# Cross-attention over a raw, feature-major context: the turns, the key norm and the softmax sums placed elsewhere

**Profiler page.** The page is one execution under the profiler, slowest core; times in us unless marked ns, Lnnn a source line. Parts: engine busy times, 40 slices in busy tenths (PEclk is TensorE's granted clock), DMA queues, the critical chain, the costliest instruction groups (busy, mean ns, idle before and its releaser), DMA issues. The chain is left out here.

```text
span 2018.5 us, 33904 instructions
## 1 busy us (share of the span) xinstructions
PE 1843.3 (91%) x10010; PEld 1513.9 (75%) x10010; DVE 1601.7 (79%) x2790; ACT 1225.7 (61%) x2259; POOL 559.9 (28%) x388
## 2 busy tenths in 40 slices
PE   5978999999999999999999999999698756999995
PEld 4757777777777777777777777777485446999994
DVE  6758888898798988988889889878574856888863
ACT  3436666666676666766766767666452425777751
POOL 3022423334234232342342423412003731000003
PEclk9989999999999999999999999999798977999996
DMA  4621111111111111111111111010552026666632
GB/s 157 269 74 36 40 49 56 40 40 47 53 47 38 38 57 48 43 42 58 45 38 40 55 48 46 22 32 11 197 199 99 1 100 214 210 214 204 219 119 73
DMA packets 158260, 172.49 MB, mean 85 GB/s; under 512 B 13528, under 2 KB 124912, under 8 KB 158192
## 3 DMA queue, kind: packets, MB, share of 16 engines
q1 hardware_dynamic: 156656, 167.44, 25.6%
q0 software_dynamic: 1536, 4.20, 0.6%
HBM read 127.04 MB, written 44.56 MB: 85 GB/s over the span
## 5 line engine op out<-in xcount | busy, mean ns | idle before, releaser
L590 POOL TENSOR_TENSOR cl<-nrm,ch 128x255 fp32r<-128x255 f32 (+1 forms) x208 | 308.8, 1487 | 577.0 <-DVE ch L762 577.0
L688 ACT ACTIVATE s<-score 128x512 f32<-128x512 f32 (+1 forms) x416 | 248.4, 597 | 352.2 <-PE score L127 352.1
L721 DVE TENSOR_TENSOR s<-s,most 128x512 f32<-128x512 f32 (+1 forms) x416 | 321.9, 774 | 69.4 <-ACT most L664 69.4
L727 DVE TENSOR_TENSOR pl<-s,ph 128x512 fp32r<-128x512 f32 (+1 forms) x416 | 357.7, 860 | 0.7 <-ACT ph L670 0.7
L125 PE MATMUL acc<-ph,cl 128*128 128x512 f32 (+1 forms) x832 | 342.3, 411 | 1.4 <-DVE pl L727 1.4
L125 PE MATMUL score<-qsh,tl 128*128 128x512 f32 (+1 forms) x832 | 339.0, 407 | 0.8 <-DVE tl L756 0.8
L127 PE MATMUL score<-qsh,th 128*128 128x512 f32 (+1 forms) x832 | 326.7, 393 | 0.0
L126 PE MATMUL score<-qsl,th 128*128 128x512 f32 (+1 forms) x832 | 326.6, 393 | 0.0
L127 PE MATMUL acc<-ph,ch 128*128 128x512 f32 (+1 forms) x832 | 326.0, 392 | 0.0
L126 PE MATMUL acc<-pl,ch 128*128 128x512 f32 (+1 forms) x832 | 325.6, 391 | 0.0
L739 DVE TENSOR_TENSOR top<-top,s 128x512 f32<-128x512 f32 (+1 forms) x352 | 250.2, 711 | 19.4 <-ACT s L688 19.3
(11 more groups left out here) (257 smaller groups left out, 3456.6 us busy)
## 6 DMA issues: line engine op xcount, KB each, us to landing
raw<-in_ctx_in SPq DMA_DIRECT2D x192, 128.0 KB, 2.0
wr<-in_W SPq DMA_DIRECT2D x45, 512.0 KB, 4.8
queries_scratch<-stage SPq DMA_DIRECT2D x32, 512.0 KB, 3.5
qr<-queries_scratch SPq DMA_DIRECT2D x64, 256.0 KB, 3.3
outputs_scratch<-o SPq DMA_DIRECT2D x64, 256.0 KB, 2.4
at<-outputs_scratch SPq DMA_DIRECT2D x16, 1024.0 KB, 7.6
wr<-in_Wg SPq DMA_DIRECT2D x15, 1024.0 KB, 7.1
wr<-in_Wl SPq DMA_DIRECT2D x15, 1024.0 KB, 5.7
```

What stands on the lines that cost most here:

```text
L590: pool.tensor_tensor(cl[0:rows(t), t, 1:DIM], nrm[0:rows(t), t, 1:DIM], ch[0:rows(t), t, 1:DIM].bitcast(F32), ALU.subtract).then_inc(r_low, 1)
L688: act.activation(s[0:n, u, t, :], score[0:n, slot(0, u, t) % 2, :], ACT.Copy).then_inc(copied, 1)
L721: v.tensor_tensor(s[0:n, u, t, :], s[0:n, u, t, :], most[0:n, u, :], ALU.subtract).then_inc(shifted, 1)
L727: v.tensor_tensor(pl[0:n, ring(t), :], s[0:n, u, t, :], ph[0:n, ring(t), :].bitcast(F32), ALU.subtract).then_inc(p_low, 1)
```

**Timings so far.**

- time, median of 3 runs: 2017.91 us (2017.11 to 2163.83)
- profiled execution: its own time, its span: 2020.24 us, 2018.5 us
- TensorE matmuls busy: 1843.3 us, 91% of the span
- VectorE busy: 1601.7 us, 79%
- ScalarE busy: 1225.7 us, 61%
- GpSimd busy: 559.9 us, 28%
- mean granted TensorE clock: 0.961
- read, written in HBM: 127.04 MB, 44.56 MB

**Task.**

```python
def _L0_xattn_ref(x, context, Wq, Wkv, Wo, ln_g, ln_b):
    ...
    ctx = _layernorm(context, ln_g, ln_b)
    q = x @ Wq
    kv = ctx @ Wkv
    k, v = jnp.split(kv, 2, axis=-1)
    ...
    sim = jnp.einsum('bhid,bhjd->bhij', q, k) * scale
    attn = jax.nn.softmax(sim, axis=-1)
    out = jnp.einsum('bhij,bhjd->bhid', attn, v)
    out = out.transpose(0, 2, 1, 3).reshape(B, Nq, INNER)
    return out @ Wo
...
x = x + _L0_xattn_ref(_layernorm(x, axis=-1), ctx_1024, ...)
```

**Patch.** The context is also handed over with its features on partitions (`turned`), raw; the splitting for the score works on that, and `turn` is gone. The mean of the norm goes into the key weights, which are multiplied by the gain and centred over the features before the queries are made; the scale per key, `rstd`, is applied when the score is copied from PSUM, from a copy `rnow`. The normalised rows with keys on partitions stay, for the weighted sum. The maximum is subtracted straight from PSUM. The attended context is stored as it is, by one copy on ScalarE, sums and all; `project_out` loads the sums, inverts them, brings the inverses to one row per head, spreads them with two matmuls for each half of a pair, and multiplies them in behind the value weights. Its input buffer has three halves in place of four.

```diff
+    def load_turned(self, sp, turned_in, turned_last, n, g, arrived):
+
+        if g < GROUPS - 1:
+            sp.dma_start(self.turned[:, TG * g:TG * (g + 1)],
+                         turned_in[bass.ds(n, 1), :, TG * g:TG * (g + 1)].rearrange("a p t c k -> p (a t) c k")
+                         ).then_inc(arrived, 16)
+        else:
+            sp.dma_start(self.turned[:, KT - 1, :, 0:LAST],
+                         turned_last[bass.ds(n, 1)].rearrange("a p c k -> p (a c) k")).then_inc(arrived, 16)
...
+                v.wait_ge(row_in, 16)
+                v.tensor_tensor(wk[:, :, :], wk[:, :, :], gain_row[:, :].unsqueeze(1).broadcast_to([P, PAIRS, DIM]),
+                                ALU.mult).then_inc(wk_scaled, 1)
+                v.wait_ge(wk_scaled, 1)
+                v.tensor_reduce(wk_sum[:, :], wk[:, :, :], AX_X, ALU.add).then_inc(wk_summed, 1)
+                v.wait_ge(wk_summed, 1)
+                v.tensor_scalar(wk_mean[:, :], wk_sum[:, :], 1.0 / DIM, None, ALU.mult).then_inc(wk_meaned, 1)
+                v.wait_ge(wk_meaned, 1)
+                v.tensor_tensor(wk[:, :, :], wk[:, :, :], wk_mean[:, :].unsqueeze(2).broadcast_to([P, PAIRS, DIM]),
+                                ALU.subtract).then_inc(wk_centred, 1)
...
-                    take(act, lambda o, i, g: act.activation(o, i, ACT.Copy, scale=g), p, 0, k_act)
+                    take(act, lambda o, i: act.activation(o, i, ACT.Copy), p, 0, k_act)
...
+                    for n, g in later(k.groups(at_turned)):
+                        wait(sp, t_low, tile(n - 1, min(TG * (g + 1), KT)))
+                        cx.load_turned(sp, turned_in, turned_last, n, g, turned_arrived[g])
...
-                    for n, t in k.context(at_turn):
-                        wait(pe, c_norm, tile(n - 1, t) + 1)
-                        wait(pe, t_low, tile(n, t))
-                        for c in range(DC):
-                            m = pe.transpose(turn[:, c, 0:rows(t)], nrm[0:rows(t), t, c * P:(c + 1) * P],
-                                             ident[0:rows(t), 0:rows(t)])
-                        m.then_inc(c_turn, 1)
...
-                            wait(pe, scaled, DC * (unit(r, u) - 1))
+                            wait(pe, drained, unit(r, u) - 1)
...
+                            m = pe.transpose(misc[:, u, q, :], top[:, q * P:(q + 1) * P], ident[:, :])
                         m.then_inc(top_turned, 1)
...
-                        along_partitions(pe, top_col_s, top_spread)
-                    if (f := k.unit(KT + LAG + 1)):
                         r, u = f
-                        pe.wait_ge(sum_row, unit(r, u) + 1)
-                        ahead = unit(r, u) + 2
-                        pe.wait_ge(top_row, min(ahead, UNITS) if isinstance(r, int) else ahead)
+                        pe.wait_ge(top_col, unit(r, u) + 1)
                         for q in range(4):
-                            m = pe.matmul(misc[:, 0, q:q + 1], sums[0:1, q * P:(q + 1) * P], ones[0:1, 0:1],
-                                          start=True, stop=True)
-                        m.then_inc(sum_col, 1)
-                    if (f := k.unit(KT + LAG + 3)):
-                        pe.wait_ge(inverted, unit(*f) + 1)
-                        along_partitions(pe, inv_col_s, inv_spread)
+                            m = pe.transpose(misc[:, u, q, :], top_col_s[:, q:q + 1].broadcast_to([P, P]), ident[:, :])
+                        m.then_inc(top_spread, 1)
...
-                    if (f := k.unit(KT + 4)):
-                        r, u = f
-                        act.wait_ge(top_spread, unit(r, u) + 1)
-                        wait(act, shifted, KT * (unit(r, u) - 1))
-                        act.activation(most[:, u, :], misc[:, :, :], ACT.Copy).then_inc(top_row, 1)
+                    for n in k.batch(0):
+                        if not isinstance(n, int) or n > 0:
+                            act.wait_ge(c_shift, n)
+                        wait(act, copied, SLOTS * n)
+                        act.activation(rnow[:, :], rstd[:, :], ACT.Copy).then_inc(rated, 1)
...
-                        act.activation(s[0:n, u, t, :], score[0:n, slot(0, u, t) % 2, :], ACT.Copy
-                                       ).then_inc(copied, 1)
-                    for n, t in k.context(at_turn):
-                        act.wait_ge(c_turn, tile(n, t) + 1)
+                        if u == 0 and t == 0:
+                            act.wait_ge(rated, r + 1)
+                        act.activation(s[0:n, u, t, :], score[0:n, slot(0, u, t) % 2, :], ACT.Copy,
+                                       scale=rnow[0:n, t:t + 1]).then_inc(copied, 1)
...
-                        act.activation(th[:, t, :, 0:m], turn[:, :, 0:m], ACT.Copy).then_inc(t_high, 1)
+                        act.activation(th[:, t, :, 0:m], turned[:, t, :, 0:m], ACT.Copy).then_inc(t_high, 1)
                     if (f := k.unit(KT + LAG)):
                         r, u = f
                         act.wait_ge(multiplied, KT * (unit(r, u) + 1))
-                        wait(act, sum_col, unit(r, u))
-                        act.activation(sums[0:1, :], acc[0:1, u, 0, :], ACT.Copy).then_inc(sum_row, 1)
-                    if (f := k.unit(KT + LAG + 4)):
-                        r, u = f
-                        act.wait_ge(inv_spread, unit(r, u) + 1)
-                        wait(act, scaled, DC * unit(r, u))
-                        act.activation(inv[:, :], misc[:, :, :], ACT.Copy).then_inc(inv_row, 1)
+                        wait(act, o_out[u], 16 * DC * r)
+                        act.activation(o[:, u], acc[:, u], ACT.Copy).then_inc(drained, 1)
...
-                            v.wait_ge(top_row, unit(r, u) + 1)
-                        v.tensor_tensor(s[0:n, u, t, :], s[0:n, u, t, :], most[0:n, u, :], ALU.subtract
+                            v.wait_ge(top_spread, unit(r, u) + 1)
+                        v.tensor_tensor(s[0:n, u, t, :], s[0:n, u, t, :], misc[0:n, u], ALU.subtract
...
-                        v.tensor_tensor(tl[:, t, :, 0:m], turn[:, :, 0:m], th[:, t, :, 0:m].bitcast(F32),
+                        v.tensor_tensor(tl[:, t, :, 0:m], turned[:, t, :, 0:m], th[:, t, :, 0:m].bitcast(F32),
                                         ALU.subtract).then_inc(t_low, 1)
...
-                    if (f := k.unit(KT + LAG + 2)):
-                        r, u = f
-                        v.wait_ge(sum_col, unit(r, u) + 1)
-                        wait(v, inv_spread, unit(r, u))
-                        v.reciprocal(inv_col_s[:, :], misc[:, 0, 0:4]).then_inc(inverted, 1)
-                    if (f := k.unit(KT + LAG + 5)):
-                        r, u = f
-                        v.wait_ge(inv_row, unit(r, u) + 1)
-                        wait(v, o_out[u], 16 * DC * r)
-                        for c in range(DC):
-                            v.tensor_tensor(o[:, u, c, :], acc[:, u, c, :], inv[:, :], ALU.mult).then_inc(scaled, 1)
...
                 for p in range(PAIRS):
+                    sp.dma_start(sums[p * B:(p + 1) * B, :], OT[p, 0, 0]).then_inc(sums_in, 16)
+                for p in range(PAIRS):
+                    if p == 1:
+                        sp.wait_ge(inverted, 1)
+                        sp.dma_start(IV.rearrange("k b n -> (k b) n"), parts_of_one[:, :]).then_inc(parts_out, 16)
+                        sp.wait_ge(parts_out, 16)
+                        sp.wait_ge(whose_made, 1)
+                        for hh in range(2):
+                            sp.dma_start(ir[hh * PAIRS:(hh + 1) * PAIRS, :].rearrange("k (b t) -> k b t", t=NQ),
+                                         IV[:, :, hh * NQ:(hh + 1) * NQ]).then_inc(parts_in, 16)
                     for t in range(2):
-                        if p >= 2:
-                            sp.wait_ge(at_low, 2 * (p - 2) + t + 1)
-                        sp.dma_start(at[:, p % 2, t], OT[p, :, :, t * B // 2:(t + 1) * B // 2, :]
-                                     ).then_inc(at_in[p % 2][t], 16)
+                        j = 2 * p + t
+                        if j >= 3:
+                            sp.wait_ge(at_low, j - 2)
+                        sp.dma_start(at[:, j % 3], OT[p, :, :, t * B // 2:(t + 1) * B // 2, :]
...
+                            pe.wait_ge(i_copied, 2 * (p - 1) + t + 1)
+                        cols = slice(t * HALF, (t + 1) * HALF)
+                        pe.matmul(pi[:, t, :], whose_r[:, p, :], irl[:, cols], start=True, stop=False)
+                        pe.matmul(pi[:, t, :], whose_r[:, p, :], irh[:, cols], start=False, stop=True
+                                  ).then_inc(i_made, 1)
+                        if p >= 1:
+                            pe.wait_ge(v_scaled, 2 * (p - 1) + t + 1)
...
+                act.wait_ge(parts_in, 32)
+                act.activation(irh[:, :], ir[:, :], ACT.Copy).then_inc(parts_high, 1)
...
-                        act.wait_ge(v_made, 2 * p + t + 1)
```

(64 more changed lines are left out.)

105 lines of the change are left out of this document (69 added, 36 removed).

**After the run.** Change in run time: -5.8%.

The kernel after took 1903.48 us (median of 4 runs, 1900.73 to 1905.28), against 2019.25 us for the kernel before (median of 4 runs, 2017.11 to 2163.83): a ratio of 0.9422, 95% interval 0.940 to 0.9445. That is 5.8% or 116 us faster; one run of the kernel before, 2163.83 us, was in the chip's slower state, and without it the difference of the medians is 114 us. The forecast was 1922 us.

The account below looks back on a forecast made before the run. TensorE was taken to set the attention stage's pace, with VectorE just behind; 115 us gained there plus 5 returned less 25 given back made 95 us faster, 1922 us, 8 times in 10 between 1888 and 1965.

Parts of the forecast that it names:

- the waits for the turn: Attention stage: TensorE's waits for VectorE's half of the turn, 8.5 us per 400 us window, would go.
- the sums and inverses: Attention stage, per unit: carrying sums to columns costs 1.18 us, spreading the inverses an estimated 0.44 us; both would go.
- the turns: Attention stage, TensorE: each pair of turns costs 0.22 us, 64 pairs or 14 us per 400 us window.
- The gain in the stage: Attention stage: 39 us per 400 us window, 3.25 windows, so up to 126 us, counted as 115.
- The haircut for waits that would return: Attention stage: 115 us counted in place of up to 126, as some waits should return elsewhere.
- The strongest way to the other side: VectorE reaches 3.13 us per step, the attention stage gains nothing, the 25 us stay: about 2043 us.
- 25 us were to be given back: Output stage and start: 7 us matmuls, 8 us inverses through memory, 5 us chain, some 5 us key weights.
- The 8 us until the inverses have gone through memory: Output stage: an estimated 8 us given back until the inverses have gone through memory.
- the shorter end of a unit: Attention stage, end of a unit: being shorter, it returns about 5 us.
- The 7 us of added matmuls: Output stage, TensorE: 32 more matmuls give back 7 us.
- the chain, estimated at 5 us: Output stage: the longer chain per half gives back an estimated 5 us.
- 5 us were expected for the key weights: Start of the kernel: scaling and centring the key weights ahead of the split gives back some 5 us.

**Why the prediction was right.**

The main cause is the one forecast: in the attention stage TensorE sets the pace, and the change took from it all that was neither a score nor a weighted-sum matmul, except for turning and spreading the maximum. A step went from 3.13 to 2.80 us, and from the first to the last `acc` matmul the stage went from 1267.0 to 1136.5 us. The three parts, taken out one after another, were 32.4 us (the waits for the turn), 49.8 (the sums and inverses) and 48.3 (the turns). Point by point:

- **The gain in the stage was estimated at 115 us out of up to 126; it was 130.5.** The haircut for waits that would return was wrong in the combination: TensorE showed no wait at all there. Of the three terms the turns, at 0.22 us a pair or 46 us, measured 48.3 (two kernels without waits that differ in them and in the copy of the maximum, which is worth 2.2). The sums and inverses, at 1.18 + 0.44 us per unit or 52 us, measured 49.8. The waits for the turn, counted as 8.5 us in 400 or 27 us, were worth 32.4 when they alone were removed by order.
- **The sum treated the terms as independent, which they are only without the wait.** With the sums alone moved, the kernel gained just 9 us: the stage fell by 30.3 us, not 50, since TensorE arrived earlier at the one buffer of the turn and waited 14.7 us in 400 for it in place of 8.5. With the wait ordered away as well it gained 63 us. The whole change removes both, so its sum came out right.
- **VectorE was said to stay just behind TensorE at about 2.6 us per step.** It needs 2.50 us (445.7 of 500 us, at 2.80 us per step), so the margin to TensorE was 0.30 us, about the 0.25 forecast. There was no more: a copy of 0.30 us more in each step brought VectorE to 98% and lengthened the stage by 2.4 us; one of 0.43 us lengthened it by 61 and made TensorE wait. The strongest way to the other side, VectorE at 3.13 us, was 0.6 us per step away. The extra time forecast for a split of the key tile that reads SBUF alone did come (it now takes up to 2.5 us beside GpSimd's work, 0.57 on average in place of 0.41), and was paid for by the subtraction of the maximum from PSUM (0.675 in place of 0.785) and the lost multiplication. With the copy of the maximum put back, VectorE was busy 27 us more in 500, and the stage was still only 2.2 us longer.
- **25 us were to be given back, 20 of them behind the attention stage.** It was 18.5 us, so the sum agrees, but by luck, as no term does. The 8 us until the inverses have gone through memory, and the 5 us expected back from the shorter end of a unit, were together zero: from the last `acc` to the first `pv` matmul are 28.1 us in both kernels. Whether the two cancel there or neither exists, no run separates. The 7 us of added matmuls were hidden: leaving out seven eighths of them shortened the output stage by 1.3 us. The cost was the chain, estimated at 5 us: VectorE and ScalarE hand each half back and forth in 5.40 us, where TensorE needs 4.6. Splitting each input half one half later opened it in the middle and took 5.3 of the 18.5 us back (1896.05 us). Of the other 13, about 5 us are by estimate the added matmuls, which show once the chain is out of the way. Another 1.3 us lie in the middle, and 6.5 at the two ends of the stage, where TensorE waited 4.1 us for the low part of the output weights; the rest stays open.
- **At the start, 5 us were expected for the key weights.** The last key matmul of the queries started 4.0 us later (100.1 in place of 96.1 us), and 7 to 9 us later in six other profiled executions with the same start (102.8 to 104.8). Moving the work behind the split of the tokens made the query matmuls earlier and not the key matmuls, and gained nothing. Against it the stage's own start got faster, since it no longer turns tiles, which the forecast left out: the first score came 0.9 us earlier (2 to 4 us later in those six), and the first `acc` matmul followed it 6.3 us sooner.

So 1922 us stood 18.5 us above the 1903.48 us measured. Between the two profiled executions, which differ by 119.5 us where 95 were forecast, the difference is made of 15.5 us in the stage (130.5 in place of 115), 12 at the start (7 us gained in place of 5 lost) and 1.5 in the output stage, less the 5 us of the shorter end of a unit that did not show.

**What to carry to other kernels.**

Price what is taken from the engine that sets the pace by the distance between starts, not by the durations in the rows, and ask of every wait beside it whether it grows when the engine gets there sooner: a gain next to a single-buffered hand-over shows in full only once the hand-over is off the path. Look for that hand-over first; here one instruction moved ahead of three others was worth 38 us without any new data layout. And where work goes to a stage with another balance, read the order in which two helping engines serve each other there: a chain of four instructions, and not the matmuls that came with it, set the time of the stage. Read busy time in a window that lies wholly inside the stage: one that ran 12 us past its end made VectorE look almost a third freer than it was.

**What the runs showed of the hardware.**

- A turn of 128 x 128 has a record of 272 to 279 ns, but a pair of them moved the next matmul by just 0.22 us, and 208 pairs were worth 46 to 48 us, 0.22 to 0.23 each. The Trainium skill (TensorE: Matmul & The Clock Gate, Part 4: PE-mode transpose) gives about 275 ns for a turn of that size, in bf16, in a kernel. For the record these rows, in fp32, agree, but not for what it costs in a row of matmuls. Eight tiny matmul records of one column, by contrast, cost 1.18 us.
- A scale per partition made ScalarE's copy from PSUM longer: 690 in place of 597 ns for 128 x 512. It cost no time here, since ScalarE was busy 392 of 500 us (700 to 1200 us).
- When VectorE's subtraction reads one source from PSUM, its long records vanish: at most 689 ns, against 1225 in the same kernel with that source copied to SBUF and 2459 in the kernel before. GpSimd gains too: against that same kernel the mean of its `cl`, 500 to 900 us, is 1108 in place of 1812 ns, and of its `qsl` 2.5 in place of 6.6 us. The order of VectorE's work does as much: with the split of the turn moved first in the kernel before, and the subtraction reading SBUF as ever, the mean of `cl` fell from 1617 to 1065 ns.
- In the output stage of the kernel after, TensorE waited 1.69 us, ran at full pace for about 0.8 us, and then its matmuls followed at 0.43 in place of 0.23 us for 3 us. The granted clock was 0.50 there (1358.8 to 1361.6 us), the lower level, 1.2 GHz. Over the stage it was 0.92 on average, against 0.95 before. This did not set the time: two kernels with 0.93 took 92.3 us for the stage, like the kernel after, and the one in which each input half is split one half later, which had 0.96, still took 13 us more than the kernel before.
